# A new order of steps on four engines in a six-layer local-attention kernel

**Profiler page.** How to read it: one execution, slowest core, us unless ns; L and a number is a source line. 1 busy time by engine, 2 the same in 40 slices (tenths; PEclk the granted TensorE clock), 3 DMA queues, 4 the chain that set the end, 5 groups by cost and what they waited for, 6 DMA issues and landing times.

```text
span 543.3 us, 12650 instructions; the slowest of 8 cores (535.0 to 543.3 us)
## 1 busy us (share of the span) xinstructions
PE 497.4 (92%) x4960; PEld 323.9 (60%) x4960; DVE 341.1 (63%) x793; ACT 281.0 (52%) x519; POOL 155.0 (29%) x111
## 2 busy tenths in 40 slices
PE   2779999888999999999999999999999999999985
PEld 0333443445767677576675766756767677676663
DVE  4753460376775767757677587676775767757632
ACT  2124345253555564566645655556555574565631
POOL 0211400162530524406235062241531514306100
PEclk9985699999999999999999999999999999999995
DMA  7472000000010003200032000420004000100000
GB/s 212 72 177 95 1 1 1 1 0 2 12 69 1 2 10 110 78 2 1 2 117 79 2 1 2 118 78 1 2 1 118 1 2 2 40 2 1 2 2 15
DMA packets 22668, 19.54 MB, mean 36 GB/s; under 512 B 10580, under 2 KB 19922, under 8 KB 21842
## 3 DMA queue, kind: packets, MB, share of 16 engines
q1 hardware_dynamic: 22610, 18.74, 12.4%
HBM read 18.54 MB, written 0.20 MB: 34 GB/s over the span
## 4 chain that ended last, share of the span: by engine, by line
PE 77%; ACT 9%; DVE 5%; issue 5%; DMA 2%; POOL 1%; SPq 1%; ACTq 0%; POOLq 0%; DVEq 0%
PE ring L808 11%; PE ring L818 8%; PE ring L881 7%; PE bank L892 6%; PE bank L916 5%; PE ring L905 5%; PE ring L836 4%; PE bank L934 4%; PE bank L828 3%; PE ring L875 3%; PE bank L956 3%; ACT L1118 3%; PE bank L730 2%; PE ring L849 2%; PE ring L713 2%
## 5 line engine op out<-in xcount | busy, mean ns | idle before, releaser
L606 POOL TENSOR_TENSOR arena<-arena 128x720 f32<-128x720 f32 x48 | 82.6, 1721 | 83.7 <-DVE arena L1278 81.8
L599 POOL TENSOR_TENSOR arena<-arena,tab_sb 128x720 f32<-128x720 f32 x24 | 41.1, 1714 | 178.6 <-ACT arena L1046 178.6
L1046 ACT ACTIVATE arena<-arena 128x360 f32<-128x360 f32 x96 | 45.7, 499 | 60.2 <-DVE arena L1262 37.6
L808 PE MATMUL ring<-x_sh,w_qk 128*128 128x180 f32 x384 | 73.6, 329 | 2.5 <-DVE arena L1269 2.5
L808 PEld LDWEIGHTS ring<-x_sh,w_qk 128*128 128x128 f32 x384 | 58.7, 189 | 19.2 <-DVE arena L1269 16.9
L1294 DVE SCALAR_TENSOR_TENSOR arena<-ring,arena 128x360 f32<-128x360 f32 x96 | 47.6, 526 | 25.0 <-PE ring L836 24.5
L818 PE MATMUL ring<-wv_sb,x_sh 128*122 128x512 f32 x96 | 49.6, 619 | 6.4 <-DVE arena L1269 6.4
L1262 DVE STREAM_SHUFFLE arena<-ring 128x360 f32<-128x360 f32 x96 | 54.0, 562 | 0.1
L1302 DVE TENSOR_REDUCE arena<-ring 90x8 bf16<-90x512 f32 x48 | 33.0, 687 | 31.3 <-PE ring L858 31.3
L881 PE MATMUL ring<-arena 64*122 64x90 f32 x768 | 52.3, 276 | 0.0
L1269 DVE TENSOR_TENSOR arena<-ring,tab_sb 128x360 f32<-128x360 f32 x96 | 48.7, 518 | 0.3
(11 more groups left out here) (116 smaller groups left out, 746.6 us busy)
## 6 DMA issues: line engine op xcount, KB each, us to landing
w_qk<-in_L_ffn_Wqk SPq DMA_DIRECT2D x6, 1024.0 KB, 4.9
wv_sb<-in_L_ffn_Wv SPq DMA_DIRECT2D x6, 512.0 KB, 4.6
wo_sb<-in_L_ffn_Wo SPq DMA_DIRECT2D x6, 512.0 KB, 4.5
w_sb<-in_L_ffn_W SPq DMA_DIRECT2D x6, 341.0 KB, 3.0
arena<-early SPq DMA_DIRECT2D x1, 768.0 KB
w_sb<-in_L_ffn_W SPq DMA_DIRECT2D x6, 128.0 KB
tab_raw<-rotary SPq DMA_DIRECT2D x1, 720.0 KB, 13.3
arena<-masks SPq DMA_DIRECT2D x1, 528.0 KB
```

The source lines that it names most:

```text
L606: pool.tensor_tensor(dst, dst, swapped[i % 2].rearrange("p k (a t) -> p k a t", a=STEP_PAIRS), ALU.add).then_inc(s_rot, 1)
L808: mm = pe.matmul(QK_BANKS[:, k, j * UNIT:(j + 1) * UNIT], w_qk[l % 2][:, k, pair * P:(pair + 1) * P], x_sh[l % 2][:, x_window(u)], start=T ...
```

**Timings so far.**

| what | value |
|---|---|
| median of 3 executions | 545.65 us (538.69 to 599.41) |
| profiled execution: its time | 545.31 us |
| its span, slowest core | 543.3 us (cores 535.0 to 543.3) |
| TensorE matmul busy | 497.4 us (92%) |
| VectorE busy | 341.1 us (63%) |
| ScalarE busy | 281.0 us (52%) |
| GpSimd busy | 155.0 us (29%) |
| chain that ended last | TensorE 77%, ScalarE 9%, VectorE 5% |

**Reference program.**

```python
for i in range(6):
    x = attn_layer(shift_tokens(x), ...) + x
    x = ffn_layer(shift_tokens(x), ...) + x

def attn_layer(x, ...):            # 16 heads of 64, window 32
    q, k, v = split(x @ Wqkv)
    q, k = l2norm(q) * qs, l2norm(k) * ks
    q, k = rotary(q) * scale, rotary(k) / scale
    sim = where(mask, -max, q @ k.T * 8)     # 32 queries by 64 keys
    return (softmax(sim) @ v) @ Wo

def ffn_layer(x, ...):             # 128 -> 2 * 341 -> 128
    a, gate = split(layernorm(x) @ W1 + b1)
    return (a * gelu(gate)) @ W2 + b2
```

**Patch.** All four lists of steps are rewritten. On TensorE, the mask matmuls that began `rounded_scores` become a step `mk`, and the shift matmuls that began `scores` become a step `sh`; each can be placed apart from the rest. The bank is now taken by `mk` instead of `mx`. `sums` stands next to `at` of the same job. The lists are also cut at another point of the cycle, so that their indices `s` differ in offset.

```diff
@@ -400,40 +400,42 @@
 
         def tensor_steps(s):
             return [
-                ("rb", s, 1, 1), ("v", s, 1, 0), ("mx", s, 0), ("v", s, 1, 1), ("ln", s - 1), ("sk", s, 0),
-                ("mx", s, 1), ("rb", s, 2, 0), ("sums", s, 0), ("rb", s, 2, 1), ("var", s - 1), ("sk", s, 1),
-                ("rb", s, 3, 0), ("rb", s, 3, 1), ("at", s, 0), ("g01", s - 1), ("mx", s, 2), ("g2v0", s - 1),
-                ("sums", s, 1), ("at", s, 1), ("v12", s - 1), ("sk", s, 2), ("mx", s, 3), ("down", s - 1),
-                ("sums", s, 2), ("sk", s, 3), ("qk", s + 1, 0, 0), ("qk", s + 1, 0, 1), ("at", s, 2), ("sums", s, 3),
-                ("qk", s + 1, 1, 0), ("qk", s + 1, 1, 1), ("at", s, 3), ("qk", s + 1, 2, 0), ("wo", s, 0),
-                ("qk", s + 1, 2, 1), ("norm", s + 1, 0), ("qk", s + 1, 3, 0), ("qk", s + 1, 3, 1),
-                ("v", s + 1, 0, 0), ("v", s + 1, 0, 1), ("rb", s + 1, 0, 0), ("norm", s + 1, 1), ("rb", s + 1, 0, 1),
-                ("rb", s + 1, 1, 0), ("wo", s, 1)]
+                ("down", s - 1), ("mk", s, 2), ("sk", s, 1), ("mx", s, 2), ("qk", s + 1, 0, 0), ("sums", s, 1),
+                ("at", s, 1), ("sh", s, 2), ("qk", s + 1, 0, 1), ("qk", s + 1, 1, 0), ("mk", s, 3), ("mx", s, 3),
+                ("sk", s, 2), ("qk", s + 1, 1, 1), ("qk", s + 1, 2, 0), ("sh", s, 3), ("sk", s, 3), ("sums", s, 2),
+                ("at", s, 2), ("qk", s + 1, 2, 1), ("sums", s, 3), ("at", s, 3), ("norm", s + 1, 0),
+                ("qk", s + 1, 3, 0), ("qk", s + 1, 3, 1), ("wo", s, 0), ("wo", s, 1), ("v", s + 1, 0, 0),
+                ("v", s + 1, 0, 1), ("ln", s), ("rb", s + 1, 0, 0), ("mk", s + 1, 0), ("rb", s + 1, 0, 1), ("var", s),
+                ("rb", s + 1, 1, 0), ("norm", s + 1, 1), ("rb", s + 1, 1, 1), ("v", s + 1, 1, 0), ("g01", s),
+                ("mx", s + 1, 0), ("v", s + 1, 1, 1), ("mk", s + 1, 1), ("mx", s + 1, 1), ("sh", s + 1, 0),
+                ("g2v0", s), ("rb", s + 1, 2, 0), ("sk", s + 1, 0), ("rb", s + 1, 2, 1), ("rb", s + 1, 3, 0),
+                ("v12", s), ("rb", s + 1, 3, 1), ("sums", s + 1, 0), ("at", s + 1, 0), ("sh", s + 1, 1)]
 
         def scalar_steps(s):
             return [
-                ("sq", s, 3, 0), ("sq", s, 3, 1), ("vc", s, 0, 0), ("vc", s, 0, 1), ("invn", s, 1), ("sqf", s - 1),
-                ("vc", s, 1, 0), ("vc", s, 1, 1), ("exp", s, 0), ("rstd", s - 1), ("invs", s, 0), ("exp", s, 1),
-                ("ge01", s - 1), ("ge2", s - 1), ("invs", s, 1), ("exp", s, 2), ("invs", s, 2), ("exp", s, 3),
-                ("sq", s + 1, 0, 0), ("sq", s + 1, 0, 1), ("sq", s + 1, 1, 0), ("sq", s + 1, 1, 1), ("invs", s, 3),
-                ("sq", s + 1, 2, 0), ("sq", s + 1, 2, 1), ("invn", s + 1, 0)]
+                ("invn", s - 1, 0), ("sq", s - 1, 2, 0), ("sq", s - 1, 2, 1), ("sq", s - 1, 3, 0),
+                ("vc", s - 1, 0, 0), ("vc", s - 1, 0, 1), ("sqf", s - 2), ("sq", s - 1, 3, 1), ("rstd", s - 2),
+                ("invn", s - 1, 1), ("ge01", s - 2), ("vc", s - 1, 1, 0), ("vc", s - 1, 1, 1), ("ge2", s - 2),
+                ("exp", s - 1, 0), ("invs", s - 1, 0), ("exp", s - 1, 1), ("invs", s - 1, 1), ("sq", s, 0, 0),
+                ("exp", s - 1, 2), ("sq", s, 0, 1), ("sq", s, 1, 0), ("sq", s, 1, 1), ("exp", s - 1, 3),
+                ("invs", s - 1, 2), ("invs", s - 1, 3)]
 
         def vector_steps(s):
             return [
-                ("cos", s, 1, 0), ("sw", s, 1, 1), ("cos", s, 1, 1), ("sin", s, 1), ("sw", s, 2, 0),
-                ("cos", s, 2, 0), ("sw", s, 2, 1), ("cos", s, 2, 1), ("sw", s, 3, 0), ("cos", s, 3, 0),
-                ("sw", s, 3, 1), ("cos", s, 3, 1), ("rp", s, 0), ("att", s - 1, 3), ("fin", s, 0, 0),
-                ("fin", s, 0, 1), ("fin", s, 1, 0), ("fin", s, 1, 1), ("mid", s - 1), ("md", s, 0), ("sin", s, 3),
-                ("rp", s, 1), ("md", s, 1), ("fin", s, 2, 0), ("fin", s, 2, 1), ("y", s - 1), ("fin", s, 3, 0),
-                ("fin", s, 3, 1), ("att", s, 0), ("md", s, 2), ("p0", s - 1), ("att", s, 1), ("p12", s - 1),
-                ("md", s, 3), ("res", s - 1), ("sw", s + 1, 0, 0), ("sw", s + 1, 0, 1), ("cos", s + 1, 0, 0),
-                ("cos", s + 1, 0, 1), ("att", s, 2), ("sw", s + 1, 1, 0)]
+                ("sw", s + 1, 2, 0), ("cos", s + 1, 2, 0), ("sw", s + 1, 2, 1), ("cos", s + 1, 2, 1), ("att", s, 3),
+                ("sw", s + 1, 3, 0), ("cos", s + 1, 3, 0), ("sw", s + 1, 3, 1), ("cos", s + 1, 3, 1),
+                ("rp", s + 1, 0), ("mid", s), ("fin", s + 1, 0, 0), ("fin", s + 1, 0, 1), ("fin", s + 1, 1, 0),
+                ("y", s), ("fin", s + 1, 1, 1), ("md", s + 1, 0), ("rp", s + 1, 1), ("sin", s + 1, 3),
+                ("fin", s + 1, 2, 0), ("p0", s), ("fin", s + 1, 2, 1), ("md", s + 1, 1), ("p12", s),
+                ("att", s + 1, 0), ("fin", s + 1, 3, 0), ("fin", s + 1, 3, 1), ("res", s), ("md", s + 1, 2),
+                ("sw", s + 2, 0, 0), ("cos", s + 2, 0, 0), ("att", s + 1, 1), ("sw", s + 2, 0, 1),
+                ("cos", s + 2, 0, 1), ("sw", s + 2, 1, 0), ("cos", s + 2, 1, 0), ("md", s + 1, 3),
+                ("sw", s + 2, 1, 1), ("cos", s + 2, 1, 1), ("sin", s + 2, 1), ("att", s + 1, 2)]
 
         def gpsimd_steps(s):
             return [
-                ("add", s - 2, 0), ("add", s - 2, 1), ("sin", s - 2, 2), ("add", s - 2, 2),
-                ("add", s - 2, 3), ("w", s - 1, 0),
-                ("sin", s - 1, 0)]
+                ("w", s - 2, 0), ("add", s - 2, 3), ("sin", s - 1, 0), ("add", s - 1, 0), ("add", s - 1, 1),
+                ("sin", s - 1, 2), ("add", s - 1, 2)]
 
         def in_order(steps):
 
@@ -445,7 +447,7 @@
 
         HELD = [holders(*[("qk", i, k) for i in range(STEPS)], *[("rb", i, k) for i in range(STEPS)], ("v", 0, k), ("v", 1, k))
                 for k in range(2)]
-        HELD += [holders("mx", "at"), holders("norm", "sums"), holders(("wo", 0), "ln", "g01", "g2v0", "v12", "down")]
+        HELD += [holders("mk", "at"), holders("norm", "sums"), holders(("wo", 0), "ln", "g01", "g2v0", "v12", "down")]
         VAR_AT = 256
 
         def layer(u):
@@ -788,10 +790,10 @@
                 at = held.index(step)
                 if at > 0:
                     old, u, *i = held[at - 1]
-                    emptied = {"qk": s_cos, "rb": s_fin, "v": s_ve, "mx": s_max, "at": s_of, "norm": s_rp, "sums": s_lns,
+                    emptied = {"qk": s_cos, "rb": s_fin, "v": s_ve, "mk": s_max, "at": s_of, "norm": s_rp, "sums": s_lns,
                                "wo": f_mid, "ln": f_ys, "g01": f_gelu1, "g2v0": f_p0, "v12": f_prod, "down": f_res}[old]
                     done = {"qk": lambda i, k: QK_STEPS * u + 2 * i + k, "rb": lambda i, k: QK_STEPS * u + 2 * i + k,
-                            "v": lambda a, b: JOBS * u + 2 * a + b, "mx": lambda j: JOBS * u + j, "at": lambda j: JOBS * u + j,
+                            "v": lambda a, b: JOBS * u + 2 * a + b, "mk": lambda j: JOBS * u + j, "at": lambda j: JOBS * u + j,
                             "norm": lambda a: 2 * u + a, "sums": lambda j: JOBS * u + j, "wo": lambda a: u}.get(old, lambda: u)
                     pe.wait_ge(emptied, done(*i) + 1)
 
@@ -836,6 +838,16 @@
                 pe.matmul(QK_BANKS[:, k, 0:HALF_PAIRS], spread_norm[2 * (i % 2) + k], r_parts, start=True, stop=True
                           ).then_inc(s_rb, 1)
 
+            def score_mask(u, j):
+
+                a, b = job(j)
+                bank_free("mk", u, j)
+                mask = by_query[min(block_token(u, b), 1)][0:PIECE, :]
+                for h in range(2):
+                    pe.matmul(B_BANKS[0:PIECE, h, 0:QUAD * 2 * WINDOW], eye16[0:PIECE, 0:PIECE],
+                              mask.unsqueeze(1).to_broadcast([PIECE, QUAD, 2 * WINDOW]),
+                              start=True, stop=False, skip_group_check=True)
+
             def rounded_scores(u, j):
 
                 a, b = job(j)
@@ -843,12 +855,6 @@
                 pe.wait_ge(s_fin, QK_STEPS * u + 4 * a + 4)
                 if u == 0 and j == 0:
                     pe.wait_ge(s_halo, 1)
-                bank_free("mx", u, j)
-                mask = by_query[min(t, 1)][0:PIECE, :]
-                for h in range(2):
-                    pe.matmul(B_BANKS[0:PIECE, h, 0:QUAD * 2 * WINDOW], eye16[0:PIECE, 0:PIECE],
-                              mask.unsqueeze(1).to_broadcast([PIECE, QUAD, 2 * WINDOW]),
-                              start=True, stop=False, skip_group_check=True)
                 for i in range(QUAD):
                     for c in range(BLOCKS):
                         n = block_width(c)
@@ -861,11 +867,10 @@
                                            start=False, stop=(i == QUAD - 1 and c == BLOCKS - 1), skip_group_check=True)
                 mm.then_inc(s_mx, 1)
 
-            def scores(u, j):
+            def shift_scores(u, j):
 
                 n = JOBS * u + j
-                a, b = job(j)
-                l, t = layer(u), block_token(u, b)
+                t = block_token(u, j % 2)
```

(8 more changed lines are left out.)

**Outcome.** Faster: a run takes 4.4% less time than it did.

The changed kernel takes 518.79 us (median of 4 executions) beside 545.37 us before. The ratio is 0.956, with a 95% interval of 0.949 to 0.964; it leaves out the slowest execution of each kernel (599.41 us before; 557.07 us after, in which the four cores of one die had a lower TensorE clock). The forecast was 536 us with a range of 527 to 545, so the gain was named with the right sign and at about a third of its size.

A forecast was written before the change was run, and what follows sets the result against it. The prediction took the layers to be bound by TensorE: 545.65 us, less about 11 for two waits, plus 2 for a new one, gives about 537, set at 536 for some small weight-load stalls; range 527 to 545 us.

The forecast's parts named there:

- What can be won is TensorE's idle time: TensorE in the layers: idle 1.12 us of a 34.85 us steady unit, nearly all at two places, was all the gain available.
- The two waits of 6.4 and 4.8 us: Values' projection waiting for cosines, last gate for first Gelus; steps placed between remove both, about 11 us gained.
- A new wait of 0.2 us at the fourth product with the values: Fourth product reuses the third's bank, freed in about 2.35 us against 1.95 us of TensorE work; 2 us lost in all.
- Masks and shifts are the same instructions issued elsewhere: On TensorE, issuing masks and shifts as separate steps adds or removes no matmul.
- The way to the other side: Bank hand-over and GpSimd table scaling each delay in-order engines over 1 us a unit: about 558 us; slower by over 2%, 0.08.

**Why the prediction was wrong.**

The main cause of the measured gain is that the new order has independent TensorE work in nearly every trip to another engine and back, so that hardly any matmul step starts late any more: a steady unit fell from 34.87 to 32.23 us with the same matmuls. Of those 2.6 us, 1.0 was idle time that the profile marked, 0.6 more was lost by late starts that are not marked, at the same two places and at the values' projection, and 1.0 lies in the other steps, where the price of neighbouring steps is the likely part. That curing two waits is not enough, and that the steps around them must change too, is shown by the old order with just those two waits taken away: a unit took 35.15 us, 0.3 more than before. All four engines' lists changed together, and no run tells what the lists of ScalarE, VectorE and GpSimd gave by themselves.

- **"What can be won is TensorE's idle time" failed.** This is the step that broke the forecast. It took 1.12 us a unit as the ceiling. Idle time fell to 0.13, as forecast, and the unit fell by 2.64. A matmul's recorded end lies later than the moment the next could begin: the values matmuls are recorded as 0.59 us and follow each other every 0.43. A late start of up to that difference shows as busy time. The wait marked 0.55 us cost 0.72: with just the two waits taken away in the old order, the query/key steps gave back 0.71 us a unit and the rounded scores 0.54, where 0.48 was marked. The values' projection lost 0.36 us with nothing marked, most of it because the norms' spread behind it started 0.14 us after ScalarE had copied the values out of its bank. The Trainium skill, "Perfetto Trace Analysis", section "Tensor Engine Instruction (MATMUL, LD_WEIGHTS)", says that the reported end on this engine is an estimate from the instruction's size. The trace agrees: the same 4960 matmuls are 497.4 us busy before and 481.1 after.
- **The two waits of 6.4 and 4.8 us go: right.** Neither the wait of the values' projection for the cosines (6.4 us in all) nor that of the last gate for the Gelus (4.8 us) is left. But the reason given, that other steps now stand between, was too simple. With both waits taken away in the old order by a filler each, new waits came up at the norms' spread (6.6 us in all) and at a mask (4.4 us). That mask ends a trip of 4.37 us from the last gate through ScalarE's Gelu, a table load of 1.28 us, logarithm and exponential and VectorE's division, which TensorE's steps had filled just to its end. With one half of the output projection put ahead of the values in the old order the wait only moved to a query/key product (0.73 us), and a unit stayed at 35.0 us. In the old order VectorE is busy 10.36 of the 12.49 us from the first query/key product to the norms' spread, and in the new order, where the query/key products are also drawn apart, 14.11 of 18.08. That this spreading was needed is read from these two windows; no run isolated it.
- **A new wait of 0.2 us at the fourth product with the values: wrong.** The third division ends at 302.89 us in the unit looked at, and the fourth product starts at 303.24, behind its sums. No wait is marked there. The chain through ScalarE and VectorE was sized about right, 2.38 us from the exponential's start (300.51) to the division's end where 2.35 was said. TensorE's work beside it was not: from the end of the fourth scores to the fourth product it has 2.84 us of steps, where 1.95 was counted.
- **"Masks and shifts are the same instructions issued elsewhere": true, and it hid a gain.** With them put back at their products in the new order the cores took 6.7 us more, 0.56 us a unit. The mask fills a 0.3 us wait for ScalarE between two spreads of the norms.
- **Neighbours were not considered.** Sums and product side by side cost 0.66 us to the product's start, sums ahead of a shift 0.76. With sums and product parted at three places of the new order, these places cost 0.64 us a unit more, another 0.3 was lost at a fourth, and the cores took 13.1 us more in all. The new order has four groups of sums and products where the old had six. At 0.15 to 0.25 us each that is 0.3 to 0.5 us a unit, an estimate from that run, about 4 to 6 of the 26.8 us. It did not carry over to the old order: with the first product put beside its sums there a unit took 35.55 us, 0.68 more, and with all four put there 35.93 to 37.51, since each move bared a wait.
- **The way to the other side**, engines delayed by the hand-over and by the table scaling on GpSimd, did not come about: no wait of TensorE leads to an addition, though the additions' mean went from 1.72 to 1.85 us.

The parts overlap, so they need not add up. What is shown: masks and shifts as own steps, 6.7 us; three partings more, 13.1 us. The price of the two old waits with their hidden part (0.73 + 0.54 us a unit, 15 us) is read from the two traces and was given back at its places by the old order without them, though not in the total. The late norms' spread (0.36 us a unit, 4 us) is read from the traces only. The remaining 1.0 us a unit is spread over centring, gates, sums, shifts and others, and its cause is in part argued from the price of neighbours and in part open. Why a change between sums or products (122x64 weights, alternating halves of the columns) and full-width steps costs 0.1 us stays open.

**What to carry to other kernels.**

On TensorE, read distances from start to start and the late weight loads, not idle time alone, before calling idle time the ceiling of a new order. Where a row names an engine that had ended long before, look for the bank's last reader. A filler moved to one wait leaves another bare: list the trips to the other engines with their lengths, also those that TensorE's steps fill just to the end and that show no wait, and give each its own independent work, and cut constant parts (masks, shifts) out of their products to have more small fillers. Where an in-order partner works without gaps, spread the steps that feed it; moving the step that waits for it moves the wait.

**What the runs showed of the hardware.**

- Two TensorE waits of 0.65 and 0.55 us, the first ended at 305.23 us and the second at 306.39, were followed by a granted clock of 0.57 over 4 us, in the kernel with all products beside their sums in the old order; its units were 35.93 us long without the drop and about 37.5 with it, so the same pair of waits does not bring it every time; with one product moved, the pair 0.64 and 0.55 us left every steady unit at 35.55 us. In the unchanged order, with one wait of 0.48 us there, the clock stayed at 1.00. The Trainium skill, "TensorE: Matmul & The Clock Gate", section "What's actually happening", states that the clock is gated by how busy the array has been; the run agrees in kind.
- In several runs one core of eight had a low clock for longer in the opening: in the new order's profile a granted clock of 0.86 over the first 85 us beside 0.96 on its neighbour, and 517.1 us beside 509.8. That core sets the time of the kernel.
- A matmul step that waits for its bank starts some 0.14 us after the end of the copy or division that frees it: the norms' spread in all 12 units (0.14 us), the fourth job's mask (308.00 to 308.15 us). No idle time needs to be marked ahead of it.
- ScalarE's table load of 1.28 us stands in the trip from the last gate to the fourth job's mask, 4.37 us in both orders measured.
- A product that follows sums of the same column split starts 0.66 us behind them, a full-width shift 0.76 us, with no wait marked on either side.
